# Grouped attention: the second score products of two heads on 64 rows each

## The edit

The keys' low halves are written twice, [low; low], and no longer zeroed. Odd heads keep their query halves swapped, [low; high]. In units with `t` = 1 the second products of heads 0 and 1, and then of 2 and 3, use only the 64 rows that hold the query's high half: rows 0 to 63 for the even head, 64 to 127 for the odd one. The heads of a pair write different PSUM banks. Units with `t` = 0 keep 128 rows, and so add the product of the two low halves as well.

```diff
-        kb_zeroed = sem("kb_zeroed")
         def head_scores(u, h):
             L = (u % TB + 1) * P
             if u % TB:
-                return ps[:, 1 + h // 2, (h % 2) * S:(h % 2) * S + L]
+                return ps[:, 1 + h % 2, (h // 2) * S:(h // 2) * S + L]
             return ps[:, 0, h * P:h * P + L]
+        def query_halves(n, low):
+            slots = half_heads(n).rearrange("p (j e) m d -> p j (e m) d", e=2)
+            return slots[:, :, 1:3, :] if low else slots[:, :, 0:4:3, :]
...
-            for t in range(TB):
-                nc.gpsimd.memset(kb2[t][:, :, 1, :], 0.0).then_inc(kb_zeroed, 1)
...
             def token_lo(n):
-                lo, hi = (kb2[t], ka[t]) if c == KEY else (half_heads(n), half_heads(n))
-                nc.gpsimd.tensor_tensor(lo[:, :, 0 if c == KEY else 1, :], y, hi[:, :, 0, :], ALU.subtract)\
+                if c == KEY:
+                    nc.gpsimd.tensor_tensor(kb2[t], y.unsqueeze(2).broadcast_to([P, NG, 2, HD]), ka[t], ALU.subtract)\
+                        .then_inc(tok_split, 1)
+                    return
+                nc.gpsimd.tensor_tensor(query_halves(n, True), y.rearrange("p (j e) d -> p j e d", e=2),
+                                        query_halves(n, False), ALU.subtract)\
                     .then_inc(tok_split, 1)
...
-                    nc.scalar.activation(half_heads(n)[:, :, 0, :], y, ACT.Copy).then_inc(tok_hi, 1)
+                    nc.scalar.activation(query_halves(n, False), y.rearrange("p (j e) d -> p j e d", e=2), ACT.Copy)\
+                        .then_inc(tok_hi, 1)
...
-                for h in range(GH):
-                    q = qt[:, g * GH + h, t * P:(t + 1) * P]
-                    dst = head_scores(u, h)
-                    mm(dst, q, kat[b % 2][:, g, 0:L], start=True, stop=False)
-                    last = mm(dst, q, kbt[b % 2][:, g, 0:L], start=False, stop=True)
+                for pair in ((0, 1), (2, 3)) if t else ((0,), (1,), (2,), (3,)):
+                    for h in pair:
+                        q = qt[:, g * GH + h, t * P:(t + 1) * P]
+                        mm(head_scores(u, h), q, kat[b % 2][:, g, 0:L], start=True, stop=False)
+                    for h in pair:
+                        high = slice(h % 2 * HD, (h % 2 + 1) * HD) if t else slice(0, P)
+                        last = mm(head_scores(u, h), qt[high, g * GH + h, t * P:(t + 1) * P],
+                                  kbt[b % 2][high, g, 0:L], start=False, stop=True)
                 last.then_inc(a_scores, 1)
...
-            pe.wait_ge(kb_zeroed, TB)
```

More of the change, by code:

```diff
@@ L540, in sides_at @@
             return [n for n, x in enumerate(SIDE) if x[3] == u]
[L542 to L545, removed]
         def head_scores(u, h):
```

## What the kernel has to compute

```python
h = _rms(x, ln_w)
q = (h @ wq).reshape(B, S, NHEADS, HEAD_DIM)       # 32 heads
k = (h @ wk).reshape(B, S, KVHEADS, HEAD_DIM)      # 8 heads
v = (h @ wv).reshape(B, S, KVHEADS, HEAD_DIM)
q, k = _rope(q, k)
k, v = jnp.repeat(k, 4, axis=2), jnp.repeat(v, 4, axis=2)
scores = jnp.einsum('bqhd,bkhd->bhqk', q, k) / np.float32(np.sqrt(HEAD_DIM))
scores = jnp.where(causal[None, None], scores, jnp.float32(-1e+30))
attn = jax.nn.softmax(scores, -1)
o = jnp.einsum('bhqk,bkhd->bqhd', attn, v).reshape(B, S, NHEADS * HEAD_DIM)
x = x + o @ wo
```

## Where the time went without the edit

| what | value |
|---|---|
| median time, three runs | 761.84 us |
| profiled execution: its own time, span | 759.6 us, 757.4 us |
| TensorE matmul busy | 610.5 us (81%) |
| VectorE, ScalarE, GpSimd busy | 549.4, 447.7, 470.0 us |
| first score products, L2137 | 256 of them, busy 48.2 us, from 308.9 to 565.6 us |
| second score products, L2138 | 256 of them, busy 48.2 us |
| value products, L2170 (128 rows, 64 columns of the array) | 768 instructions, busy 56.2 us |
| low halves of queries and keys, L882 | 40 of 128x512, 1158 ns each |

### One profiled run, no edit

The page is one execution under the profiler, slowest core; times in us unless marked ns, Lnnn a source line. Parts: engine busy times, 40 slices in busy tenths (PEclk is TensorE's granted clock), DMA queues, the critical chain, the costliest instruction groups (busy, mean ns, idle before and its releaser), DMA issues.

```text
span 757.4 us, 16230 instructions
## 1 busy us (share of the span) xinstructions
PE 610.5 (81%) x5410; PEld 420.5 (56%) x5410; DVE 549.4 (73%) x1881; ACT 447.7 (59%) x1232; POOL 470.0 (62%) x453
## 2 busy tenths in 40 slices
PE   0247997478988778799799889999997799999970
PEld 0014665255666554467577667677785356666640
DVE  5999758867878898877588658778875845555545
ACT  4923633057888854667566655876782537767640
POOL 1050755268879773598688859867743257777750
PEclk9867998787999999999999999999999899999995
DMA  9600040335465250025222512241242823333427
GB/s 307 210 1 1 29 138 1 98 125 168 145 191 168 86 200 11 15 53 76 70 42 45 105 22 44 49 78 29 57 175 95 340 67 103 108 109 106 106 84 277
DMA packets 80401, 78.27 MB, mean 103 GB/s; under 512 B 49152, under 2 KB 70528, under 8 KB 79680
## 3 DMA queue, kind: packets, MB, share of 16 engines
q1 hardware_dynamic: 74720, 62.43, 28.4%
q0 software_dynamic: 4512, 12.71, 5.5%
q10 hardware_dynamic: 1088, 2.10, 0.8%
HBM read 47.66 MB, written 18.55 MB: 87 GB/s over the span
## 4 chain that ended last, share of the span: by engine, by line
PE 45%; DVE 18%; POOL 13%; ACT 11%; issue 9%; DMA 3%; SPq 0%; ACTq 0%; DVEq 0%; POOLq 0%
PE ps L2270 8%; PE ps L1941 6%; PE ps L2170 4%; PE ps L2153 4%; PE ps L2293 4%; ACT arena L1036 4%; POOL arena L894 3%; ACT arena L1120 3%; PE ps L2186 3%; POOL arena L888 2%; PE ps L1906 2%; DVE arena L1521 2%; PE ps L1996 2%; PE ps L1865 2%; POOL arena L821 1%
## 5 line engine op out<-in xcount | busy, mean ns | idle before, releaser
L894 POOL TENSOR_TENSOR arena<-arena,tiny 128x512 f32<-128x512 f32 x64 | 95.3, 1489 | 59.3 <-DVE tiny L1631 59.2
L1120 ACT ACTIVATE arena<-arena,tiny 128x128 f32<-128x128 f32 (+1 forms) x256 | 112.5, 442 | 0.4
L1619 DVE CUSTOM_DVE_ANT_0 arena<-ps,causal 128x128 f32<-128x128 f32 (+1 forms) x256 | 75.9, 353 | 15.0 <-issue 15.0
L2270 PE MATMUL ps<-arena 128*128 (+1 forms) x282 | 68.7, 380 | 1.1 <-DVE arena L1779 0.5
L1941 PE MATMUL ps<-arena,xt_hi 128*128 128x512 f16 x192 | 58.1, 385 | 8.6 <-ACT arena L1080 6.3
L929 POOL DMA_INDIRECT arena<-h_store,arena x47 | 45.8, 974 | 30.2 <-DVE arena L1758 16.2
L1627 DVE COPY arena<-ps 128x512 f32<-128x512 f32 x64 | 44.2, 691 | 27.4 <-PE ps L2153 24.5
L2170 PE MATMUL ps<-arena 128*64 128x128 f32 x768 | 56.2, 281 | 9.0 <-DVE arena L1635 5.3
L1772 DVE SCALAR_TENSOR_TENSOR ps<-ps,arena 128x256 f32<-128x256 f32 x47 | 20.3, 433 | 54.2 <-ACT arena L1184 54.2
L935 POOL DMA_INDIRECT y_store<-arena x47 | 46.4, 988 | 19.3 <-issue 12.2
L1036 ACT ACTIVATE arena<-arena 128x256 f32<-128x256 f32 x128 | 54.5, 502 | 3.0 <-DVE arena L1521 2.7
(11 more groups left out here) (307 smaller groups left out, 1707.1 us busy)
## 6 DMA issues: line engine op xcount, KB each, us to landing
e_store<-arena SPq DMA_DIRECT2D x13, 768.0 KB, 4.3
arena<-e_store SPq DMA_DIRECT2D x13, 768.0 KB, 9.4
work<-w_dram SPq DMA_DIRECT2D x30, 256.0 KB, 4.7
xn<-w_dram SPq DMA_DIRECT2D x18, 256.0 KB, 4.7
arena<-w_gate_up_t_dram SPq DMA_DIRECT2D x2, 1024.0 KB, 9.0
arena<-wq_dram SPq DMA_DIRECT2D x2, 1024.0 KB, 7.4
arena<-wo_dram SPq DMA_DIRECT2D x2, 1024.0 KB, 5.5
arena<-y_store SPq DMA_DIRECT2D x4, 512.0 KB, 8.8
```

The lines of the kernel that those rows point to most:

```text
L894: nc.gpsimd.tensor_tensor(p, p, arec[:, u % 4, :].unsqueeze(2).broadcast_to([P, GH, L]), ALU.mult)\
L1120: nc.scalar.activation(p, p, ACT.Exp, bias=anm[:, u % 4, h:h + 1], scale=-1.0, accum_out=asum[:, u % 4, h:h + 1]).then_inc(a_exp, 1)
L1619: last = nc.vector.tensor_tensor_reduce(ap_[u % 4][:, h, 0:L], head_scores(u, h), causal[:, S - L:S], 1.0, 3.4e38, ALU.add, ALU.min, anm[: ...
L2270: last = mm(ps[:, 2 + i % 2, :], xg[:, i % 2, x_half * KB + k, :], weights(hidden_weights(slot, w_half, k), i), start=(n == 0), stop=(n == 5))
```

## Forecast, written ahead of the run

TensorE was taken as the bound in the grouped attention, busy 46.90 of 50 us, with GpSimd close behind at 44.94. The sum was 761.8 + 3 (TensorE) + 1 (keys), given as about 765.5 us; range 759 to 770 us.

## On the chip

New time over old: 1.0091, so slower.

The changed kernel takes 768.65 us (median of 6 runs, 767.21 to 769.36) against 761.69 us for the kernel before beside it: 7.0 us more, ratio 1.0091 with a 95% interval of 1.0065 to 1.0117. Its profiled execution took 768.4 us, with a span of 766.3 us.

The account below looks back on a forecast made before the run.

Parts of the forecast that it names:

- 3 us of TensorE: Grouped attention's score products: 9.9 us for added row changes against about 7 us saved, net about 3 us longer.
- 1 us of keys: GpSimd's wider key subtraction, 0.95 us more on eight keys: two before the loop show, worth about 1 us.
- The price of the row tiling: TensorE, two-block units: a change costs about 0.10 us in, 0.11 out; three more make 0.31 us a unit.
- nearly all of TensorE's 3 us shows: Grouped attention: TensorE is the bound, so nearly all of its about 3 us lengthens the kernel's time.
- six of the eight keys mostly fit into GpSimd's slack: Keys inside the loop: 0.95 us more on each of six, mostly hidden in GpSimd's slack.
- The keys ahead of the loop: Two of eight keys stand before the loop; the first turns wait for them, worth about 1 us.
- removing the zeroing: Memsets of the keys' other halves at the start: early and off the path, so no gain was counted.
- The named way to the other side: TensorE: full to 64-row changes cost almost nothing, 7 us come off, GpSimd gives 1 back, 756 us; chance of faster 0.17.

## Looking back

### Why the prediction came out on the right side with the wrong parts

The prediction said slower, 765.5 us, from 3 us of TensorE and 1 us of keys; the measured 768.65 us is slower, inside its 759 to 770 us, and the parts are the other way round. (Its terms, 761.8 + 3 + 1, add up to 765.8.) That the time still fell inside the range is luck: about 1 us too much for TensorE and about 5 us too little for the keys partly cancel, and the wide range held the rest. The main cause is the keys' low halves written twice, a GpSimd subtraction of 2.13 us in place of 1.16: with the doubled keys and swapped queries alone, and the score products left as they were, the kernel took 768.12 us against 762.34, 5.8 of the 7.0 us.

**The price of the row tiling was right.** It was read off the cross attention as 0.10 to 0.11 us for each change between full and partial rows, against 0.11 us saved for each product that runs beside another. A two-block unit's scores went from 0.97 to 1.07 us on TensorE, 3.2 us over 32 units, where the prediction had about 3. The Trainium skill's page "TensorEngine Tiling (Array Packing)", section "Key Properties", states that changing the tiling mode, and not just the tile, drains the engine. The trace agrees in so far as each change costs time, 0.09 us going in and 0.11 coming out; that a drain is what takes it is not shown.

**That nearly all of TensorE's 3 us shows was wrong.** With the row tiling alone the loop over the units grew by 1.5 us and the time by 1.8 (762.34 to 764.18 us, an interval that just includes no change). The other runs say the same with larger sums: 23 us more on TensorE, from eight changes of form a unit, made the kernel 10.9 us slower, and two changes instead of four, 0.21 us a unit or 6.7 us saved, shortened the loop by 2.7 us only. A TensorE busy for 46.90 of 50 us looked like the bound, but it waits, mostly at the changes of sequence, on a round trip over VectorE, ScalarE and GpSimd, and there the waits take up or give back what it gains or loses: they were 8.5 us shorter than in the kernel before with eight changes a unit, and with two those of the value products were 3.6 us longer than in the changed kernel. With eight changes about 3 us more came back through its granted clock, which stayed at 1.00 where it had fallen to 0.50 in the kernel before. Between the changes of sequence, where no wait changed, the 0.10 us a unit showed in full.

**That six of the eight keys mostly fit into GpSimd's slack was wrong, and it is the step that missed most.** The slack was there, 44.94 of 50 us busy in the densest stretch, but not where the keys are. The two key blocks of the next sequence come up in neighbouring units, and there GpSimd does the first subtraction, a rotation sum, a division, the second subtraction, the next rotation sum and the next division with one pause of 0.40 us. ScalarE's exponentials of the next unit wait in its queue behind the query half that the rotation sum feeds. So a change of sequence loses 2 x 0.97 - 0.40 = 1.5 us; with the doubled keys alone the three of them took 1.5, 1.6 and 1.6 us longer than before, 4.7 in all. The keys were put at 1 us in all, and cost 5.8.

**The keys ahead of the loop were undersized too.** The first delays the first scores: from its subtraction to the first score product 6.3 us (302.58 to 308.87) became 7.25 (303.80 to 311.05). The second, not counted on the path, delays the next scores by as much again: the second unit starts 5.40 us after the first instead of 4.42. Against that, removing the zeroing gave something back, though the prediction had it off the path: four normalisations by VectorE took 1.83 us beside it and 1.38 without. Together, 2.0 + 4.7 - 0.45, about 6.2 us, against the 5.8 measured.

**The named way to the other side did not come.** It was that going between full and 64-row products costs almost nothing, 756 us. Each change was seen to cost 0.09 to 0.11 us, with two, with four and with eight of them in a unit.

### What to carry to other kernels

Tiles of rows that run side by side need several of them in a row to pay: here three more changes of form a unit, 0.31 us, ate more than the two products of 0.11 us that the pairs saved, while the same work with all four 64-row products behind each other took TensorE 0.86 us a unit instead of 0.97. What such a packing needs on other engines, here a second copy of an operand, has to be priced at the place in the queue where it runs, with the pause ahead of it, and not against the engine's share of busy time. And an engine that is 94% busy need not set the pace: what was removed or added on it moved this loop by about half, in full where its waits stayed as they were and hardly at all where it had waits to fill.

### What the runs showed of the hardware that was not expected

VectorE's sum of two operands in SBUF lasts longer while GpSimd works. The second such sum of the start took 2.54 us beside GpSimd's 2.12 us subtraction, and 0.69 us just before with GpSimd idle:

```profile
301.93 0.69 DVE L1608 TENSOR_TENSOR arena<-arena 128x512 f32<-128x512 f32 x1
303.92 2.54 DVE L1608 TENSOR_TENSOR arena<-arena 128x512 f32<-128x512 f32 x1
```

In the kernel before it took 1.57 us beside the 1.15 us subtraction; in both kernels it ended 0.54 us behind GpSimd's subtraction. So a longer GpSimd instruction also lengthens what VectorE does at the time, which is how the first key delayed the queries behind it. The Trainium skill's page "SBUF — State Buffer", section "Who interferes with whom", says that these two engines share a pair of ports under an exclusive lock; the 0.97 us on GpSimd and the same 0.97 us on VectorE agree with it.
